# Attention row spread by TensorE instead of through memory, tile signs moved earlier, and a last block finished on VectorE

**Profiler page.** One profiled execution on the slowest core, in us unless ns is written; L12 is line 12 of the kernel. 1 busy time (PEld: TensorE's weight loads), 2 busy tenths in 40 slices (PEclk: granted clock), 3 DMA queues, 4 the chain that ended last, 5 costly groups with the idle time before them and its releaser, 6 DMA issues.

```text
span 1322.4 us, 31963 instructions
## 1 busy us (share of the span) xinstructions
PE 1249.2 (94%) x12626; PEld 1232.4 (93%) x12626; DVE 1100.1 (83%) x1514; ACT 1091.5 (83%) x1773; POOL 593.4 (45%) x605
## 2 busy tenths in 40 slices
PE   7756999999999999999999999999999999999995
PEld 6745999999999999999999999999999999999995
DVE  8688989888888899888989899888989889888331
ACT  6684888888888888888888888888888878888884
POOL 1112035546455455546455455546455455535112
PEclk9967999999999999999999999999999999999998
DMA  8396664856747574865747574865747575762000
GB/s 191 77 245 129 117 112 89 167 114 117 145 84 153 103 148 95 160 121 112 145 89 153 102 149 94 161 120 110 145 91 152 98 151 97 150 130 50 1 17 9
DMA packets 65559, 155.21 MB, mean 117 GB/s; under 512 B 5440, under 2 KB 30080, under 8 KB 65408
## 3 DMA queue, kind: packets, MB, share of 16 engines
q0 software_dynamic: 36864, 134.23, 54.0%
q1 hardware_dynamic: 28544, 18.93, 5.2%
HBM read 283.12 MB, written 4.24 MB: 217 GB/s over the span
## 4 chain that ended last, share of the span: by engine, by line
PE 53%; DMA 13%; POOL 13%; DVE 11%; issue 8%; ACT 2%; DVEq 0%; SPq 0%; POOLq 0%; ACTq 0%
PE acc L844 42%; DMA adj_sb<-in_adj_dram 12%; PE mb L830 10%; DVE junk L627 4%; POOL fs L369 3%; POOL fs L371 3%; POOL fs L370 3%; DVE t_sb L684 2%; POOL fs L368 2%; POOL adj_sb L330 1%; DVE s_sb L638 1%; POOL fs L366 1%; DVE ob L563 1%; DVE bns L540 1%; ACT mb L432 1%
## 5 line engine op out<-in xcount | busy, mean ns | idle before, releaser
L844 PE MATMUL acc<-v,p_sb 128*128 128x129 f32 x8192 | 1029.8, 279 | 1.5 <-ACT acc_sb L455 1.1
L844 PEld LDWEIGHTS acc<-v,p_sb 128*128 128x128 f32 x8192 | 957.5, 192 | 2.8 <-ACT acc_sb L455 2.0
L627 DVE CUSTOM_DVE_ANT_0 junk<-s_sb,brow 128x2048 bf16<-128x2048 bf16 x248 | 576.3, 2324 | 9.6 <-DMA brow<-b_rows_dram 9.6
L684 DVE SCALAR_TENSOR_TENSOR t_sb<-a8row,nb,mb 128x512 f32<-128x512 f32 x448 | 332.1, 741 | 147.5 <-PE mb L830 147.5
L445 ACT ACTIVATE p_sb<-mb,pbias 128x512 f32<-128x512 f32 x576 | 386.3, 678 | 63.3 <-PE acc L844 61.1
L445 ACT ACTIVATE p_sb<-t_sb,bias 128x512 f32<-128x512 f32 x448 | 322.0, 719 | 120.9 <-DVE t_sb L684 102.0
L432 ACT ACTIVATE mb<-a8row,rbias 128x512 f32<-128x512 f32 x576 | 391.8, 680 | 0.0
L830 PE MATMUL mb<-diag,s_sb 128*128 128x128 bf16 x4096 | 318.6, 220 | 26.1 <-ACT mb L432 15.3
L830 PEld LDWEIGHTS mb<-diag,s_sb 128*128 128x128 bf16 x4096 | 273.7, 98 | 37.6 <-ACT mb L432 20.1
L330 POOL DMA_DIRECT2D adj_sb<-in_adj_dram x256 | 150.0, 595 | 182.1 <-DVE s_sb L638 128.7
L638 DVE TENSOR_SCALAR s_sb<-adj_sb 128x4096 bf16<-128x4096 bf16 x120 | 152.3, 1270 | 32.8 <-issue 19.0
(11 more groups left out here) (107 smaller groups left out, 412.1 us busy)
## 6 DMA issues: line engine op xcount, KB each, us to landing
adj_sb<-in_adj_dram POOLq DMA_DIRECT2D x256, 512.0 KB, 7.7
v<-in_x_dram SPq DMA_DIRECT2D x8, 512.0 KB, 7.3
a8row<-a_rows_dram SPq DMA_DIRECT2D x16, 256.0 KB, 7.8
xb<-in_x_dram SPq DMA_DIRECT2D x16, 256.0 KB, 4.0
out_dram<-ob SPq DMA_DIRECT2D x16, 256.0 KB, 2.5
brow<-b_rows_dram SPq DMA_DIRECT2D x4, 512.0 KB, 12.4
avec<-in_att_dram SPq DMA_DIRECT2D x2, 0.5 KB, 3.6
a_rows_dram<-tr_a SPq DMA_DIRECT2D x1, 32.0 KB, 10.0
```

Source lines behind the costliest of these rows:

```text
L627: V.tensor_tensor_reduce(product, mask_at(item // R, r), brow[:, k * QW:(k + 1) * QW], 1.0, -1.0, ALU.mult, ALU.max, pm[:, r, k:k + 1]).th ...
L684: V.scalar_tensor_tensor(t_sb[:, d % 3, :], a8row[:, b % 2 * BLK:b % 2 * BLK + BLK], nb8[:, j:j + 1], mb[g % BANKS][:, :], ALU.max, ALU.ad ...
L844: last = T.matmul(acc[:, c:c + DV], p_sb[:, g % 4, r * P:(r + 1) * P], v[:, j, :], start=(j == 0 and r % 2 == 0), stop=True, skip_group_ch ...
```

**Timings so far.**

| what | us |
|---|---|
| median of 3 runs (lowest, highest) | 1322.21 (1321.93, 1323.14) |
| profiled execution, its own time | 1324.15 |
| span of the profiled execution | 1322.4 |
| mean granted TensorE clock (1 is full) | 0.98 |
| TensorE matmul busy in the span | 1249.2 |
| VectorE busy; ScalarE busy; GpSimd busy | 1100.1; 1091.5; 593.4 |
| one `row_max` piece (L627), mean | 2.324 |
| first `row_max` starts; last of block 0's 16 ends | 69.78; 105.26 |
| 28 tiles of `v` scaled on VectorE (L622) | 54.62 to 60.19 |
| 3 tiles of `v` scaled on ScalarE (L512) | 0.97 |
| main loop: two steps of TensorE, start to start | 2.29 |
| last matmul of the product ends | 1306.71 |

**Reference program.**

```python
h = maximum(layernorm(x), 0)
x_tan = arctanh(norm(h)) * h / norm(h)          # per row, norms clipped
wh1, wh2 = x_tan @ a[:128], x_tan @ a[128:]
e = leaky_relu(wh1 + wh2.T, 0.2)                # 8192 x 8192
attention = softmax(where(adj > 0, e, -9e15), axis=1)
y = attention @ x_tan
y = tanh(norm(y)) * y / norm(y)                 # norm capped at 0.999
out = x + y
```

**Change tried.** Six edits. (1) The row of b no longer goes to memory and back: for each of 64 tiles TensorE multiplies a column of b, broadcast as 128 x 128, by the identity, and ScalarE copies 16 groups of 512 columns out of PSUM into `brow`. (2) Loads of `adj` start after chunk 2 of `x` (before: chunk 5), and 12 Signs of block 0 stand among the copies of the first stage (before: 4); the last 4 stand among the `brow` copies. (3) VectorE scales 12 tiles of `v` (before: 28), ScalarE scales the other 52 after the last Sign (before: 3 after each of 12 Signs). (4) In the last block VectorE does what GpSimd did, reads the sums from PSUM itself, and the output is stored in two halves. (5) In step 0 of each block TensorE multiplies the second pair of row tiles one turn of its loop later. (6) The bank-opening matmuls stand behind the spreading.

```diff
-    VA = 3
-    VD = NT - VA * R * (NQ - 1)
+    VD = 12
 # sync
-            sp.wait_ge(rows_sb, 2)
-            sp.dma_start(brow_dram..., tr_b[:, :]).then_inc(rows_out, 16)
-            sp.wait_ge(rows_out, 16)
-            load_brow(0)
+            sp.wait_ge(rows_sb, 1)
             sp.dma_start(a8_dram..., tr_a[:, :]).then_inc(rows_out, 16)
-            load_brow(1)
...
 # gpsimd
-            pool.wait_ge(x_in[NCH - 3], 16)
-            load(0, 4)
+            pool.wait_ge(x_in[2], 16)
+            load(0, 12)
             pool.wait_ge(mx_ok, 1)
             G.partition_all_reduce(...)
-            load(4, 16)
+            load(12, 8)
...
-            empties(NB); weighted(NB); root(NB); finish(NB)
 # scalar
-                    if g >= NT // 4 - R:
-                        sign(g - (NT // 4 - R))
+                    if g >= 4:
+                        sign(g - 4)
...
-            for item in range(R, NQ * R):
-                sign(item)
-                for t in range(VD + VA * (item - R), VD + VA * (item - R + 1)):
-                    nc.scalar.activation(vd(t), vd(t), ACT.Copy, scale=st[:, 13, t:t + 1]).then_inc(v_act, 1)
+            for n in range(NT // 4):
+                act.wait_ge(brow_ps, n + 1)
+                nc.scalar.activation(brow[:, n * 4 * P:(n + 1) * 4 * P], mb[n % 4][:, :], ACT.Copy
+                                     ).then_inc(brow_sb, 1)
+                if n % 4 == 3:
+                    sign(12 + n // 4)
+            for t in range(VD, NT):
+                nc.scalar.activation(vd(t), vd(t), ACT.Copy, scale=st[:, 13, t:t + 1]).then_inc(v_act, 1)
...
 # vector
-                dve.wait_ge(brow_in[k], 16)
+                dve.wait_ge(brow_sb, 4 * (k + 1))
...
+            (last block) 2 + 2 scalar_tensor_tensor from PSUM, reciprocal, vb, sq, reduce, seed,
+            3 rounds of 3 small operations, fs, tanh_in, gain, 4 scalar_tensor_tensor into ob
 # tensor
+            for n in range(NT // 4):
+                if n >= 4:
+                    pe.wait_ge(brow_sb, n - 3)
+                for k in range(4):
+                    last = T.matmul(mb[n % 4][:, k * P:(k + 1) * P],
+                                    bcol[:, 4 * n + k:4 * n + k + 1].broadcast_to([P, P]), identb[:, :],
+                                    start=True, stop=True)
+                last.then_inc(brow_ps, 1)
...
+                if g > 0 and (g - LAG - 1) % ST == 0:
+                    product_step(g - LAG - 1, (1,))
                 for behind in (g - LAG, g - LAG + 1):
                     if 0 <= behind < TOTAL:
-                        product_step(behind)
+                        product_step(behind, (0,) if behind % ST == 0 else (0, 1))
```

More of the change, by code:

```diff
@@ L106, in gat_kernel @@
         tr_a = sb("tr_a", [NT, P])
-        tr_b = sb("tr_b", [NT, P], BF16)
+        bcol = sb("bcol", [P, NT], BF16)
         pm = sb("pm", [P, R, NQ])
@@ L127, in gat_kernel @@
         mu_ps = mb[BANKS - 1][:, 0:DV]
-        tr_ps = acc[:, 1024:1024 + 2 * P]
+        tr_ps = acc[:, 1024:1024 + P]
         x_in = [sem(f"x_in{i}") for i in range(NCH)]
@@ L157, in gat_kernel @@
         rows_out = sem("rows_out")
-        brow_in = [sem(f"brow_in{q}") for q in range(NQ)]
+        brow_ps = sem("brow_ps")
+        brow_sb = sem("brow_sb")
         a8_in = [sem(f"a8_in{p}") for p in range(2)]
@@ L242, in _ @@
                         sp.dma_start(avec[:, k:k + 1], att[k * P:(k + 1) * P, :]).then_inc(a_in, 16)
-            sp.wait_ge(rows_sb, 2)
-            sp.dma_start(brow_dram.rearrange("(t p) -> t p", p=P), tr_b[:, :]).then_inc(rows_out, 16)
+            sp.wait_ge(rows_sb, 1)
+            sp.dma_start(a8_dram.rearrange("(t p) -> t p", p=P), tr_a[:, :]).then_inc(rows_out, 16)
             sp.wait_ge(rows_out, 16)
-            def load_brow(q):
-                sp.dma_start(brow[:, q * QW:(q + 1) * QW],
-                             brow_dram[q * QW:(q + 1) * QW].partition_broadcast(P)).then_inc(brow_in[q], 16)
-            load_brow(0)
-            sp.dma_start(a8_dram.rearrange("(t p) -> t p", p=P), tr_a[:, :]).then_inc(rows_out, 16)
-            load_brow(1)
-            sp.wait_ge(rows_out, 32)
             sp.dma_start(a8row[:, 0:BLK], a8_dram[0:BLK].partition_broadcast(P)).then_inc(a8_in[0], 16)
-            for k in range(2, NQ):
-                load_brow(k)
             def scores(b):
@@ L285, in _ @@
                 scores(b)
-            for b in range(NB - 3, NB):
+            for b in range(NB - 3, NB - 1):
                 store(b)
-                if b + 1 < NB:
-                    load_x(b + 1)
-            sp.wait_ge(out_ok, 16 * NB)
+                load_x(b + 1)
+            for pair in range(2):
+                sp.wait_ge(ob_ok, NB + pair)
+                rows_of = slice((NB - 1) * BLK + 2 * pair * P, (NB - 1) * BLK + (2 * pair + 2) * P)
+                sp.dma_start(out[rows_of, :].rearrange("(r p) d -> p r d", p=P), ob[:, 2 * pair:2 * pair + 2, :]
+                             ).then_inc(out_ok, 16)
+            sp.wait_ge(out_ok, 16 * (NB + 1))
         @block.gpsimd
@@ L407, in _ @@
                 load(item + 22, 2)
[L408 to L411, removed]
         @block.scalar
@@ L500, in _ @@
                         nc.scalar.activation(st[:, 11, :], st[:, 10, :], ACT.Ln).then_inc(log_ok, 1)
-                    if g >= NT // 4 - R:
-                        sign(g - (NT // 4 - R))
+                    if g >= 4:
+                        sign(g - 4)
             act.wait_ge(rows_ps, 1)
-            nc.scalar.activation(tr_b[:, :], tr_ps[0:NT, P:2 * P], ACT.Copy).then_inc(rows_sb, 1)
             nc.scalar.activation(tr_a[:, :], tr_ps[0:NT, 0:P], ACT.Copy).then_inc(rows_sb, 1)
-            for item in range(R, NQ * R):
-                sign(item)
-                for t in range(VD + VA * (item - R), VD + VA * (item - R + 1)):
-                    nc.scalar.activation(vd(t), vd(t), ACT.Copy, scale=st[:, 13, t:t + 1]).then_inc(v_act, 1)
+            for n in range(NT // 4):
[6 more added lines that the diff above has]
+                nc.scalar.activation(vd(t), vd(t), ACT.Copy, scale=st[:, 13, t:t + 1]).then_inc(v_act, 1)
             for g in range(AHEAD):
@@ L517, in _ @@
                 act_block(b)
-            for pair in range(2):
-                save_acc(NB - 1, pair)
             tanh(NB)
@@ L608, in _ @@
             link(V.tensor_scalar(glob[:, 1:2], mxg[:, 2:3], -1.0, -1.0, ALU.mult, ALU.add))
-            V.tensor_scalar(st[:, 3, :], st[:, 1, :], glob[:, 1:2], BSC, ALU.subtract, ALU.mult
+            V.tensor_scalar(bcol[:, :], st[:, 1, :], glob[:, 1:2], BSC, ALU.subtract, ALU.mult
                             ).then_inc(rows_in, 1)
@@ L765, in _ @@
                 dve_block(b)
[L766 to L770, removed]
-            fin_gain(NB)
+            b = NB - 1
+            dve.wait_ge(ob_ok, b)
+            for pair in range(2):
+                if pair == 0:
+                    dve.wait_ge(first_ok, NB)
+                else:
+                    dve.wait_ge(pv_ok, NB * ST)
+                for r in (2 * pair, 2 * pair + 1):
+                    c = bank_of(b, pair) + r % 2 * DV
+                    last = V.scalar_tensor_tensor(acc_sb[:, r, :], musum[:, :], flag[:, b % 2, r:r + 1],
+                                                  acc[:, c:c + DV], ALU.mult, ALU.add)
@@ new lines, in _ @@
+            after(counted(last))
+            after(counted(V.reciprocal(fs[:, 0, :], acc_sb[:, :, D])))
+            after(counted(V.tensor_tensor(vb[:, :, :], acc_sb[:, :, 0:D],
+                                          fs[:, 0, :].unsqueeze(2).broadcast_to([P, R, D]), ALU.mult)))
+            after(counted(V.tensor_tensor(sq[:, :, :], vb[:, :, :], vb[:, :, :], ALU.mult)))
+            after(counted(V.tensor_reduce(fs[:, 11, :], sq[:, :, :], AX_X, ALU.add)))
+            after(counted(V.tensor_scalar(x2, fs[:, 11, :], TINY, None, ALU.max)))
@@ new lines, in _ @@
+            after(counted(V.tensor_scalar(y.bitcast(I32), x2.bitcast(I32), -0.5, float(ROOT_MAGIC),
+                                          ALU.mult, ALU.add)))
+            w = fs[:, 3, :]
+            for k in range(3):
+                after(counted(V.tensor_tensor(w, y, y, ALU.mult)))
+                after(counted(V.scalar_tensor_tensor(w, w, -0.5, x2, ALU.mult, ALU.mult)))
+                after(counted(V.scalar_tensor_tensor(y, w, 1.5, y, ALU.add, ALU.mult)))
+            after(counted(V.tensor_tensor(fs[:, 5, :], x2, y, ALU.mult)))
@@ new lines, in _ @@
+            V.tensor_scalar(fs[:, 6, :], fs[:, 5, :], EPS, None, ALU.max).then_inc(tanh_in, 1)
+            V.tensor_scalar(fs[:, 8, :], y, 1.0 / EPS, None, ALU.min).then_inc(inv_ok, 1)
+            fin_gain(NB)
+            dve.wait_ge(gain_ok, NB)
+            dve.wait_ge(xb_in, 16 * NB)
+            dve.wait_ge(out_ok, 16 * b)
+            for r in range(R):
+                last = V.scalar_tensor_tensor(ob[:, r, :], vb[:, r, :], fs[:, 10, r:r + 1], xb[:, r, :],
```

(18 more changed lines are left out.)

**Outcome.** Run time went down by 0.92%.

| | before | after |
|---|---|---|
| median of 6 runs, us (lowest, highest) | 1322.98 (1321.93, 1325.49) | 1311.54 (1310.64, 1311.63) |
| ratio to before, 95% interval | 1 | 0.9908 (0.9896 to 0.9920) |
| profiled execution, its own time; its span | 1324.15; 1322.4 | 1311.63; 1309.8 |
| row of b ready (start of the instruction that makes it) | 53.04 | 59.68 |
| first maximum starts; last ends | 69.78; 105.26 | 63.62; 99.10 |

The kernel is 11.4 us faster. By the two spans, 12.6 us: 6.1 us up to TensorE's last long wait, 0.4 us in the main stage (1187.13 to 1186.72 us), 6.1 us behind the last product (15.69 to 9.63 us). The spans say 1.2 us more than the medians because the profiled execution before was itself 1.2 us over its median (1324.15 against 1322.98 us).

What follows compares the result with a forecast made beforehand. The main stage was taken as bound by TensorE, 2.29 us for two steps, with VectorE's maxima setting the end of the front. Sum: 1322.2 - 4 (front) - 5 (end) - 1 (waits) = 1312 us, range 1306 to 1318.

Steps and rivals of the forecast that it cites:

- three terms: Gains forecast: front before the main stage 4 us, end behind the last matmul 5 us, small waits at block starts 1 us.
- The replaced transfers: Before the main stage: matmuls and ScalarE copies replace two transfers of 15.1 us; first maximum near 57 us, 12.8 us sooner.
- The price of the moved Signs: First stage: eight more Signs make ScalarE the limit, about 6.4 us a chunk in chunks 3 to 6; 8.3 us lost, 9 taken.
- The allowance for late masks: First stage: loss from moved Signs taken as 9 instead of 8.3 us, in case mask transfers come late.
- The end: Behind the last matmul: VectorE replaces GpSimd's 11.8 us finish; store issued near 1314 instead of 1319.1 us, 5 us sooner.
- The small waits at block starts: Main stage: unchanged but for small waits at block starts, worth perhaps 1 us in all.
- The way to the slower side: First stage: mask loads contend with x, Signs wait, stage ends 20 us later, time 1324 us; chance of slower 0.06.

**Why the prediction was right, and what it missed.**

The forecast was 1312 us, within 1306 to 1318; measured were 1311.54 us. Of its three terms two were too small and one too large: 4, 5 and 1 us forecast, 6.1, 6.1 and 0.4 us in the profiles. That the sum came within 0.5 us is partly luck.

The main cause of the gain is twofold, about half each by the profiles. Before the main stage, the row of b reaches the partitions through TensorE and ScalarE: from the row being ready to the first maximum 3.9 us instead of 16.7 us. The longer first stage takes back 6.6 of these 12.8 us. Behind the last product, VectorE alone finishes the last block: 9.6 us instead of 15.7 us.

- **The replaced transfers: right, 12.8 us forecast and 12.8 us measured.** With the spreading alone, where VectorE still scaled 28 tiles of `v`, the stretch took 7.1 us; so 9.7 us are the spreading's and 3.1 us come from VectorE scaling 16 tiles fewer.
- **The price of the moved Signs: right in kind, mis-sized.** The forecast had 6.4 us for a chunk, 8.3 us of delay, and took 9. A chunk took 6.31 us, the relu of chunk 7 came 7.5 us late, and the row of b 6.6 us. About 0.5 us of what the forecast had too much is x having arrived sooner in this profile (statistics of the second chunk at 7.50 instead of 7.94 us). Another 0.8 us came back behind the relu: from it to the square root of the norms 4.3 us instead of 5.1 us, since VectorE had done its other work and took the relu's output 1.0 us behind its start instead of 2.0 us. The allowance for late masks was not needed: no Sign in the first stage waited for one. With the early Signs as the only change the kernel took 1330.6 us (1322.6 before), the row of b 6.5 us late.
- **The end: right in kind, mis-sized.** 5 us forecast, 6.1 in the profile: the store's issue came 5.5 us sooner behind the last product, and the half-size stores ended 0.5 us sooner after it, which the forecast left out. As the only change it gave the same end (9.7 us) and a time of 1318.7 us, a gain of 2.9 to 6.0 us.
- **The small waits at block starts: 1 us forecast, 0.4 seen in the profile, nothing in time.** With its edit (the second pair of row tiles multiplied one turn later) undone in the new kernel the time was 1310.9 us, and the waits that it was meant for stayed away.
- **The way to the slower side, transfers of masks and `x` in each other's way,** was there by half. The last chunk of `x` came so late that VectorE waited 5.5 us for it, and the mean that its relu needs was ready at 40.6 instead of 34.2 us. But every mask came in time for its Sign, ScalarE reached that relu only at 42.88 us, and so the late chunk stayed 2.2 us short of costing anything.

What the forecast did not see is why the Signs' move is worth its 6.6 us; it has the move as a cost alone. Spreading alone gets the last maximum done at 98.1 us, sooner than the whole change (99.1 us), and yet took 1318.9 us. There GpSimd stood idle for 8.8 us behind its last mask load (96.6 us), which held the diagonals from 98.9 to 105.35 us. In that gap the trace has two records MODIFY_POOL_CONFIG (96.66 and 96.69 us, 0.04 us each), as it has ahead of the all-reduce (17.41 and 17.44 us); what GpSimd does from there to the first diagonal no record shows. In the kernel before, the same stretch had 10.0 us to hide in, 1.2 us more than the 8.8 us it took here. In the whole change the last load is issued at 78.0 us and the records stand at 78.6 us, so that by the longest stretch seen (11.3 us, an estimate) such a stretch is over near 90 us, before the diagonals' input comes at 99.9 us. So the early Signs pay, by the profiles, not by feeding VectorE but by ending the loads early. That the stretch can be moved is shown from both sides, with the spreading alone: one early multiplication on GpSimd, placed behind the all-reduce, let the diagonals start at 98.25 us, sooner than in the whole change (100.0 us), with the Signs where they stood before, and the time fell from 1318.9 to 1315.5 us; placed ahead of the all-reduce, it left them at 104.6 us and the time at 1319.0 us (one run). The forecast was spared this by luck: had the Signs stayed, its sum would have had no term for these 6.4 us.

What was not tried is the whole change with the Signs left where they were and the early multiplication. With the spreading and the early multiplication the maxima ended at 97.3 us, 1.8 us sooner than in the whole change (99.1 us), so it might be the faster kernel; that is an estimate.

That is also why the single edits don't add up. By their ratios alone they are worth 3.7 us (spreading), 4.4 us (end) and -7.8 us (early Signs), 0.3 us in sum against 11.4 us together. Alone, the spreading moved the start of the diagonals by 0.8 us only (106.17 to 105.35), and TensorE's first products with them by 1.7 us (108.17 to 106.44). On top of the early Signs, spreading and shorter scaling moved the first maximum from 75.81 to 63.62 us and the diagonals' products on TensorE from 114.20 to 102.01 us: all 12.2 us got through.

One thing stays open: the main stage, from TensorE's last long wait to the last product, took 1184.6 to 1187.4 us in the eight profiles, and no edit explains which had which. So differences of 2 us between single edits, and the 1 to 2 us by which their times miss the shifts in their profiles, can't be assigned.

**What to carry to other kernels.**

Replacing a round trip through memory is worth what the next consumer was waiting for and no more: look for who ends its wait next (here VectorE's own scalings, the Signs, then GpSimd). Work moved ahead into a stage that another engine bounds is free only up to the idle time in that stage: here 1.2 us a chunk were free and 3.6 us were put in. The same holds for the transfers that such a move brings along: here the last chunk of `x` came 2.2 us short of being the limit. And a step that hides behind a wait (here GpSimd's idle stretch behind the all-reduce, 1.2 us short of showing) must be priced as if it were on the path as soon as what hid it gets shorter.

**What the runs showed of the hardware that was not expected.**

GpSimd's first elementwise instruction behind a partition all-reduce came 8.77 and 8.80 us after it had issued its last mask load in two kernels, and 11.25 us after four loads in a row in a third. The timelines show no instruction in that time; the trace has a pair of MODIFY_POOL_CONFIG at its start, under 0.1 us long, and from the pair to the instruction it is 8.6 us in the two kernels and 11.1 us in the third. The same kind of instruction ahead of the all-reduce ran without such a stretch (at 2.34 us), and mask loads behind the all-reduce, which began at 51.84 us with the spreading alone, were issued from 52.11 us on, so the idle stretch can be placed where GpSimd would wait anyway.

TensorE's granted clock between 50 and 100 us was 0.76 before and 0.99 after. The spreading's matmuls are not enough to raise it: with the spreading as the only change it was 0.74, and 0.89 when one multiplication on GpSimd was put ahead of the all-reduce. What raised it wasn't tried. The higher clock brought nothing, since the maxima, which set the length of this stretch, need nothing from TensorE once `brow` is there: from 100 to 130 us, behind 7.8 us without work, it was 0.79 (0.72 before, behind 10.8 us), and the first 16 products behind TensorE's last long wait (4.3 us) took 3.75 us at a granted clock of 0.50 (113.86 to 117.61 us), where 16 products took 2.00 us at 1.00 (from 121.09 us on). These are the windows of each engine before (times, busy us, granted clock, DMA share, GB/s):

```profile
50.00:100.00 50.00, 27.92 (x152) 24.72 (x151) 38.59 (x73) 36.98 (x54) 8.95 (x17) 0.76 0.97 216
100.00:130.00 30.00, 17.61 (x147) 17.02 (x148) 26.15 (x32) 13.22 (x21) 6.88 (x9) 0.72 0.65 125
```

and after:

```profile
50.00:100.00 50.00, 31.53 (x233) 29.36 (x233) 45.02 (x84) 40.67 (x83) 4.72 (x10) 0.99 0.49 101
100.00:130.00 30.00, 23.29 (x200) 22.36 (x201) 25.21 (x27) 17.39 (x28) 6.90 (x9) 0.79 0.74 141
```

The columns of busy time are TensorE's matmuls and weight loads, VectorE, ScalarE and GpSimd.
